# Windowed attention: transposes two rounds behind their scores, in pairs of one round, weighted values a further round behind

### What is the reference?

```python
bq = q.reshape(b, h, w, WINDOW, d) * QK_SCALE        # WINDOW 128, 8 heads of 64
bk, bv = (look_around(bk), look_around(bv))          # the window before and this one: 256 keys
sim = jnp.einsum('bhwid,bhwjd->bhwij', bq, bk)
sim = jnp.where(mask, -jnp.finfo(sim.dtype).max, sim)
attn = jax.nn.softmax(sim, axis=-1)
out = jnp.einsum('bhwij,bhwjd->bhwid', attn, bv)
...
x = x + o @ wo
```

### Which lines change?

TensorE's list in `attend` is put in another order: in round d the transposes are those of units 2d-4 and 2d-3 (before: 2d-3 and 2d-2), the weightings those of 2d-6 and 2d-5 (before: 2d-5 and 2d-4). The transpose of unit 0 ahead of the loop goes into it, and the last two weightings stand behind it. In VectorE's list the copy of an even unit's transposes comes two steps later. ScalarE's and GpSimd's lists are as they were.

```diff
-                turn_probs(0)
                 for d in range(EARLY // 2, UNITS // 2 + 2):
                     if d < UNITS // 2:
                         scores(n, d)
-                    both(turn_probs, 2 * d - 3)
-                    both(weigh_values, 2 * d - 5)
+                    both(turn_probs, 2 * d - 4)
+                    both(weigh_values, 2 * d - 6)
                     if next_made is not None and d >= UNITS // 2:
                         now(pe, s_masked, n)
                         values(next_made, d - UNITS // 2)
-                weigh_values(UNITS - 1)
+                both(weigh_values, UNITS - 2)
...
-                    if 3 <= u < UNITS + 3 and (u - 3) % 2 == 0:
-                        copy_turned(u - 3)
+                    if 5 <= u < UNITS + 5 and (u - 5) % 2 == 0:
+                        copy_turned(u - 5)
```

### Where does the old version spend its time?

The page is one execution under the profiler, slowest core; times in us unless marked ns, Lnnn a source line. Parts: engine busy times, 40 slices in busy tenths (PEclk is TensorE's granted clock), DMA queues, the critical chain, the costliest instruction groups (busy, mean ns, idle before and its releaser), DMA issues. The chain is left out here.

```text
span 1910.4 us, 35220 instructions
## 1 busy us (share of the span) xinstructions
PE 1703.8 (89%) x11192; PEld 901.2 (47%) x11192; DVE 1256.5 (66%) x2782; ACT 1102.6 (58%) x2406; POOL 577.7 (30%) x791
## 2 busy tenths in 40 slices
PE   3579999769999999999999999999999999767996
PEld 3544444334545455454554544545455454424665
DVE  8653545265865858668586685866858668427986
ACT  4733434346655666556665566655666557426774
POOL 1536667411413224132241322413224132220000
PEclk9889999879999999999999999999999999879998
DMA  3742231331120311203122231111211101052110
GB/s 103 188 128 83 68 100 45 97 70 36 32 51 15 66 33 33 46 20 66 28 72 56 73 67 31 35 44 22 66 27 39 44 22 44 1 114 56 45 44 33
DMA packets 77302, 107.13 MB, mean 56 GB/s; under 512 B 10856, under 2 KB 52920, under 8 KB 76984
## 3 DMA queue, kind: packets, MB, share of 16 engines
q1 hardware_dynamic: 75064, 102.16, 21.0%
q0 software_dynamic: 2176, 4.19, 1.4%
HBM read 57.70 MB, written 14.90 MB: 38 GB/s over the span
## 5 line engine op out<-in xcount | busy, mean ns | idle before, releaser
L2025 POOL TENSOR_SCALAR norm_work<-norm_work,inv_sums 128x256 f32<-128x256 f32 x512 | 248.0, 497 | 270.3 <-DVE inv_sums L1732 270.0
L1922 ACT ACTIVATE norm_work<-masked,neg_top 128x256 f32<-128x256 f32 x512 | 254.4, 499 | 123.8 <-DVE neg_top L1724 84.1
L2033 POOL TENSOR_TENSOR wide<-hidden,wide 128x512 bf16<-128x512 f32 x80 | 108.4, 1355 | 581.6 <-ACT wide L1959 581.6
L1449 PE MATMUL banks<-ident,norm_work 128*128 128x128 f32 x1024 | 160.0, 286 | 61.8 <-POOL norm_work L2025 22.6
L1724 DVE CUSTOM_DVE_ANT_0 masked<-banks,mask 128x256 f32<-128x256 f32 x496 | 187.5, 417 | 21.8 <-PE banks L1431 11.7
L98 PE MATMUL banks<-oT,layer_parts 128*128 128x512 bf16 x448 | 171.4, 383 | 6.3 <-DVE oT L1784 4.6
L100 PE MATMUL banks<-oT,layer_parts 128*128 128x512 bf16 x448 | 170.8, 381 | 0.0
L99 PE MATMUL banks<-oT,layer_parts 128*128 128x512 bf16 x448 | 170.8, 381 | 0.0
L1449 PEld LDWEIGHTS banks<-ident,norm_work 128*128 128x128 f32 x1024 | 112.4, 143 | 120.6 <-POOL norm_work L2025 59.5
L1465 PE MATMUL banks<-wide,V 128*64 128x128 f32 x2048 | 145.0, 282 | 0.0
L1651 DVE TENSOR_TENSOR with_cos<-raw,rope 128x1024 f32<-128x1024 f32 x64 | 92.4, 1444 | 47.5 <-ACT raw L1892 47.5
(11 more groups left out here) (336 smaller groups left out, 3659.9 us busy)
## 6 DMA issues: line engine op xcount, KB each, us to landing
halves_swapped<-raw SPq DMA_DIRECT2D x256, 128.0 KB, 2.3
rope<-in_rope SPq DMA_DIRECT2D x64, 256.0 KB, 4.8
late<-in_weights SPq DMA_DIRECT2D x16, 523.0 KB, 5.3
next_layer<-late SPq DMA_DIRECT2D x16, 261.5 KB, 3.9
tk_x<-in_x SPq DMA_DIRECT2D x8, 512.0 KB, 3.6
layer_parts<-lags SPq DMA_DIRECT2D x8, 512.0 KB, 7.7
gate_branch<-ACC SPq DMA_DIRECT2D x8, 512.0 KB, 3.1
x_rows<-in_x SPq DMA_DIRECT2D x8, 512.0 KB, 4.5
```

The lines of the kernel that those rows point to most:

```text
L1449: last = turn_over(ps[:, 4 + u % 2, at:at + P], probs[:, u % (DEEP + 1), e, b * P:(b + 1) * P], m["ident"][:, :])
L1922: f(probs[:, u % (DEEP + 1), e, :], masked(u, e), ACT.Exp, scale=-1.0, bias=neg_top[:, u % DEEP, e:e + 1], accum_out=sums[:, w, h:h + 1]). ...
L2025: g.tensor_scalar(probs[:, u % (DEEP + 1), e, :], probs[:, u % (DEEP + 1), e, :], inv_sums[:, w, 2 * p + e:2 * p + e + 1], 1.0, ALU.mult, ...
L2033: g.tensor_tensor(hh[:, LO, j, :], hidden[:, j % 2, :], hh[:, HI, j, :], ALU.subtract)\
```

### What were the times without the change?

| | |
|---|---|
| median of 3 runs | 1914.28 us (1913.87 to 1920.37) |
| profiled execution | 1912.26 us, span 1910.4 us |
| granted clock of TensorE, mean | 0.965 |
| TensorE busy | 1703.8 us, 89% |
| VectorE / ScalarE / GpSimd busy | 1256.5 / 1102.6 / 577.7 us |
| exponential of one head (L1922) | 497 ns median, x512 |
| normalising one head (L2025) | 478 ns median, x512 |
| mask and maximum of one head (L1724) | 417 ns mean, x496 |
| copy of turned probabilities, VectorE (L1738) | 686 ns mean, x128 |
| split of an output (L1743) | 680 ns mean, x64 |

### What was predicted before the run?

TensorE was taken as the bound, with only its idle time before attention's transposes, about 62 us, to win. Stalls of 16 x 0.6 = 10 us more gave 1924 us; the forecast was 1924.5 us, range 1902 to 1945.

### Did it help?

The edit cost 1.0% of the run time.

The kernel after takes 1929.43 us (median of 7 runs, 1927.92 to 1943.98) against 1914.19 us before (median of 7). The ratio is 1.0103, with a 95% interval of 1.0069 to 1.0136: slower by 1%.

A forecast was written before the change was run, and what follows sets the result against it.

The forecast's parts named there:

- a loss of 0.6 us a turn by stalls: Attention, all 16 turns: waits followed step by step start the projection about 0.6 us later, 10 us more in all.
- the wait for normalised probabilities is exchanged for one for VectorE's copy: Typical attention round: 0.2 us waiting for VectorE's copy before the first transpose replaces 0.21 us before the second.
- The long wait in a round where VectorE also splits an output: Attention rounds with an output split (0.68 us) on VectorE: the copy comes that much late and the whole round waits.
- the 1.36 us stall at the start "moves rather than ends": Start of attention: the 1.36 us stall stays, because the first copy now waits for the exponentials of unit 4.
- a tighter ring: Attention rounds: exponentials, reciprocal, copy, transpose, slot-reusing exponentials take some 2.5 us plus handovers, against about 2.9 us of TensorE work.
- The forecast's other side: Start of attention: early scores feed VectorE and ScalarE, saving 16 x 1.36 = 22 us, to 1892 us; over 0.5% faster: 0.23.

### Why the forecast of a small loss came true for another reason

**The main cause.** The change slowed the kernel because TensorE now waits 2.79 us in one piece at the start of a turn's attention, and its granted clock falls to half inside that gap, so that the work behind it runs slower. In one traced turn the clock was 0.62 of full speed over the 4 us around the end of the gap and 0.53 over the next 4. The transposes, weightings and scores behind the gap took 1.97, 1.98 and 1.56 us, against 1.09, 1.09 and 0.88 in a turn with the same gap whose clock stayed full. That adds 2.45 us; 11 turns of the traced run took 39.2 to 39.8 us for attention and what stands around it, against 37.4 at full clock. With the gap filled by matmuls that nobody reads, and everything else as in the change, the kernel took 1912.48 us, 1.0008 times the kernel before (0.9997 to 1.0018).

Does the size fit? Taken turn by turn against the run with the gap filled, the 13 turns with a fall lost 29 us, and the span of the traced run is 29.5 us over the kernel before. In those turns the clock records show some 82 us at half, so a microsecond at half cost 0.36. The median run has a clock of 0.954; at 1927 us that is 177 us at half in all, 43 more than the 134 of the kernel before at 0.965. 43 x 0.36 is 15.5 us, as an estimate; the medians differ by 15.2.

**The step that failed: a loss of 0.6 us a turn by stalls.** The forecast followed the waits through one turn, found the output projection 0.6 us later, and took 16 times that, 10 us. At full clock a turn of the changed kernel takes 37.38 us, against 37.42 to 37.49 before: the term is 0.0 to -0.1 us. What the change really added, about 2.4 us in each of 11 turns of the traced run, came from the clock, which the forecast didn't consider. The time, 1929.43 us against 1924.5 forecast, and the direction came right by luck: the sum behind them didn't hold.

**Right: the wait for normalised probabilities is exchanged for one for VectorE's copy.** In the steady rounds before, TensorE waited 0.21 us for GpSimd in front of the second transpose of a round. After, it waits 0.35, 0.24 and, once, 1.05 us for VectorE in front of the first, for the copy of turned probabilities that frees their PSUM bank. In the rounds that repeat, the exchange is nearly even, two waits of some 0.2 us against 0.35 and 0.24. The long wait in a round where VectorE also splits an output is real, but the end of attention before had waits of 0.78 and 0.23 us of its own.

**Half right: the 1.36 us stall at the start "moves rather than ends".** The forecast saw that the first copy of a turn would now stand behind the exponentials of unit 4, and it does: the gap ends when that copy is done. It didn't add up what remains: the waits of 0.71 and 1.36 us of the kernel before, with work between them, become 0.56 and 2.79 us. TensorE waits 1.28 us more there; the turn is no longer for it, since the waits behind are fewer and the transposes then run eight in a row, in 1.09 us, where two runs of four took 0.66 us each. Whether the clock falls because the wait is in one piece or because there is more of it at that place, no run separates.

**Not shown: a tighter ring.** The forecast drew a ring of waits: exponentials, reciprocal, VectorE's copy, transposes, and then the exponentials that reuse the slot of the probabilities. The place of the copy does cost time: with the copy one step earlier in VectorE's list, a turn at full clock takes 35.8 us instead of 37.38, and the kernel 0.9914 of the time before (0.9890 to 0.9937). About half of that comes from the gap at the start, which becomes 1.30 and 0.70 us. But the link that closes the ring didn't tighten: ScalarE's exponentials waited 17.0 us for transposes in the trace after, against 39.0 before. And as turns at full clock are equal, the copy's place doesn't explain the difference between the two kernels.

**The forecast's other side didn't come.** It supposed that the scores which run ahead at the start would keep the other engines fed and do away with the 1.36 us stall, 22 us in all. They do run ahead, and TensorE then waits longer, 2.79 us, for the same copy.

In this trace the clock fell during a gap that came back once a turn, and each turn paid for it anew. The Trainium skill, page "TensorE: Matmul & The Clock Gate", section "HAM oscillation — how this bites in real kernels", describes this pattern: a wait between bursts of matmuls, there for a transfer, throttles the clock, and the next burst starts slow, at each step of the loop. This case agrees, with a fall in 13 of the 15 turns behind the first and none there once the gap was filled. The cost is easy to miss, since the view of waits shows the gap but not the slow matmuls behind it.

What stays open: why the fifteenth turn kept its clock with the same gap of 2.79 us, and why the clock still fell in half of the turns when the copy came earlier, where no wait at the start of attention is longer than 1.30 us. On the first, the trace gives one hint. From the tenth to the fourteenth turn the clock records show falls 81.92 us apart, while the turns came 82.09 us apart. So each fall began a little earlier in its turn, 5.31 us behind the last feed-forward product at first and 4.63 at last; the next turn was the one that had none. Whether this drift spared it isn't shown.

### What carries over to other kernels?

When instructions are put in another order on an engine that is nearly always busy, look at how its idle time is spread as well as at its sum: where waits gather at one place the granted clock can fall, and the price is paid in the work behind them, where the list of waits doesn't show it. Compare a turn at full clock with a turn at full clock before blaming the order; if they are equal, fill the gap with matmuls that nobody reads and see whether the time comes back. And when work is moved later in one engine's list, look at what stands in front of the copy that frees its buffer in another engine's list: moving that copy by one step brought 0.9% here against the kernel before, and the reordering without it cost 1%.

### What did the runs show of the hardware?

TensorE's granted clock fell to half inside a gap of 2.79 us, in the turn that starts at 1156 us. The engine had been busy without a break longer than 0.16 us for some 40 us, until a wait of 0.56 us at 1157 us, and was busy 1.99 of the last 3.5 us before 1160 us; the clock then stayed low through 5.9 us of work without a pause, from 1161.84 to about 1167.8 us. One turn with the same waits kept its full clock. In the kernel before, waits of 0.71 and 1.36 us with matmuls between them went with a short fall in four turns, at 0.5 to 0.7 us each, and with none in eight. With VectorE's copy one step earlier, waits of 0.56, 1.30 and 0.70 us went with a fall in about half of the turns. Three matmuls of 512 columns in the gap, 2.84 us of extra work in every turn, made no turn between the first and the last longer and brought the time from 1.0103 back to 1.0008 of the kernel before.
